# Attention of a graph network: where TensorE issues each batch of ten value steps

**Trace summary.** How to read it: one execution, slowest core, us unless ns; L and a number is a source line. 1 busy time by engine, 2 the same in 40 slices (tenths; PEclk the granted TensorE clock), 3 DMA queues, 4 the chain that set the end, 5 groups by cost and what they waited for, 6 DMA issues and landing times. The chain is left out here.

```text
span 1204.2 us, 19750 instructions
## 1 busy us (share of the span) xinstructions
PE 1061.8 (88%) x6706; PEld 881.6 (73%) x6706; DVE 745.8 (62%) x2360; ACT 582.0 (48%) x1085; POOL 438.1 (36%) x519
## 2 busy tenths in 40 slices
PE   3677898995999999999899499989999999989953
PEld 2455676785778888888698499777888888869842
DVE  5434664621767777777577521076777777757788
ACT  5433213231656666666524223365666666652445
POOL 5446665300434444444112100043444444411304
PEclk9878898998999999999999799999999999999985
DMA  6022230139841212123300452484121212321303
GB/s 135 22 90 73 70 114 25 39 71 216 201 101 35 57 35 56 36 47 108 105 1 22 135 117 55 98 193 106 35 56 36 56 35 46 110 79 23 68 2 86
DMA packets 52295, 90.27 MB, mean 75 GB/s; under 512 B 15714, under 2 KB 34014, under 8 KB 51944
## 3 DMA queue, kind: packets, MB, share of 16 engines
q1 hardware_dynamic: 52200, 89.04, 30.1%
HBM read 36.50 MB, written 21.61 MB: 48 GB/s over the span
## 5 line engine op out<-in xcount | busy, mean ns | idle before, releaser
L966 POOL TENSOR_SCALAR probs<-probs,mass_inv 125x1250 f32<-125x1250 f32 x160 | 211.0, 1319 | 359.1 <-DVE mass_inv L1091 359.1
L986 PE MATMUL banks<-k_stack,q_stack 128*125 128x416 f32 (+1 forms) x960 | 299.0, 398 | 19.4 <-DVEq L1069 14.0
L1082 DVE CUSTOM_DVE_ANT_0 probs<-banks,scores_bias 125x416 f32<-125x416 f32 (+1 forms) x480 | 267.3, 582 | 61.0 <-PE banks L986 56.6
L1000 PE MATMUL banks<-ident,probs 125*125 125x125 f32 x1600 | 259.9, 277 | 7.2 <-DVE probs_t L1073 5.2
L1000 PEld LDWEIGHTS banks<-ident,probs 125*125 125x125 f32 x1600 | 242.6, 188 | 30.2 <-issue 22.7
L1052 ACT ACTIVATE probs<-probs,neg_peak 125x1250 f32<-125x1250 f32 x160 | 213.4, 1334 | 53.4 <-DVE neg_peak L1105 53.4
L1041 ACT ACTIVATE probs_t<-banks 125x500 f32<-125x500 f32 x320 | 152.6, 478 | 115.6 <-PE banks L1000 115.4
L1015 PE MATMUL banks<-probs_t,v_pair 125*64 125x250 f32 x1600 | 186.2, 379 | 0.9 <-ACT probs_t L1041 0.9
L986 PEld LDWEIGHTS banks<-k_stack,q_stack 128*125 128x125 f32 x960 | 147.3, 192 | 47.7 <-issue 27.5
L1015 PEld LDWEIGHTS banks<-probs_t,v_pair 125*64 125x64 f32 x1600 | 107.4, 136 | 54.3 <-ACT probs_t L1041 1.3
L1073 DVE COPY probs_t<-banks 125x500 f32<-125x500 f32 x160 | 108.1, 676 | 56.6 <-PE banks L1000 56.6
(11 more groups left out here) (245 smaller groups left out, 1429.1 us busy)
## 6 DMA issues: line engine op xcount, KB each, us to landing
q_stack<-q_split SPq DMA_DIRECT2D x160, 125.0 KB, 2.3
scores_bias<-edge_bias SPq DMA_DIRECT2D x8, 1171.9 KB
edge_bias<-bias_row SPq DMA_DIRECT2D x10, 585.9 KB
k_stack<-k_hi SPq DMA_DIRECT2D x16, 312.5 KB, 5.4
k_stack<-k_lo SPq DMA_DIRECT2D x16, 312.5 KB, 5.7
resid<-residual SPq DMA_DIRECT2D x2, 2500.0 KB, 9.5
values<-v_stage SPq DMA_DIRECT2D x2, 2400.0 KB
residual<-t SPq DMA_DIRECT2D x4, 625.0 KB, 2.9
```

What stands on the lines that cost most here:

```text
L966: nc.gpsimd.tensor_scalar(probs[:, u % 4, :], probs[:, u % 4, :], mass_inv[:, u % 4:u % 4 + 1], 1.0, ALU.mult, ALU.mult).then_inc(att["pro ...
L986: mm = nc.tensor.matmul(pb[0:NT, t % 5, 0:sn], q_stack[:, n % 2, half, part, tile * NT:(tile + 1) * NT], k_stack[:, head * N + s0:head * N ...
L1000: mm = nc.tensor.transpose(pb[0:NT, 5 + t % 2, j * NT:(j + 1) * NT], probs[:, u % 4, (j0 + j) * NT:(j0 + j + 1) * NT], ident[0:NT, 0:NT])
L1082: nc.vector.tensor_tensor_reduce(out=probs[:, slot % 4, s0:s0 + sn], in0=pb[0:NT, t % 5, 0:sn], in1=scores_bias[:, (n % GROUPS) * GROUP + ...
```

**Timings so far.**

| what | before |
|---|---|
| time, median of 3 runs | 1206.53 us (1205.21 to 1206.63) |
| the profiled execution's own time | 1205.97 us |
| its span | 1204.2 us |
| TensorE busy | 1061.8 us (88%) |
| VectorE busy | 745.8 us (62%) |
| ScalarE busy | 582.0 us (48%) |
| GpSimd busy | 438.1 us (36%) |
| TensorE busy from 400 to 440 us | 40.00 of 40.00 us |
| VectorE, ScalarE, GpSimd busy from 400 to 440 us | 30.56, 26.75, 18.02 us |
| granted TensorE clock from 400 to 440 us | 1.00 of full |
| value steps (L1015), matmul records | 1600, busy 186.2 us |

**Reference program.**

```python
q = ((x @ Wq[l].T + bq[l]) * scaling).reshape(n, H, DH)
k = (x @ Wk[l].T).reshape(n, H, DH)
v = (x @ Wv[l].T).reshape(n, H, DH)
scores = jnp.einsum('ehd,ehd->eh', q[tgt], k[srcidx])
m = jax.ops.segment_max(scores, tgt, num_segments=n)
p = jnp.exp(scores - m[tgt])
s = jax.ops.segment_sum(p, tgt, num_segments=n)
w = p / (s[tgt] + 1e-16)
agg = jax.ops.segment_sum(w[:, :, None] * v[srcidx], tgt, num_segments=n)
```

**Modification.** A batch of value steps is issued one slot later and inside it: between the second score chunk and the second transposes, where it stood at the end of the slot, behind the third transposes. The lag of the batches in slots grows from 7 to 8, and with it the number of slots and the slot in which ScalarE takes the output of a pass, both of which are derived from it.

```diff
-        T_LAG, PV_LAG = 3, 7
+        T_LAG, PV_LAG = 3, 8
...
                         for i in range(3):
                             if slot < UNITS:
                                 scores(slot, i)
+                            if i == 1 and slot >= PV_LAG and piece in PV_BATCHES:
+                                values(n, PV_BATCHES[piece])
                             if 0 <= u < UNITS:
                                 turned(u, i)
-                        if slot >= PV_LAG and piece in PV_BATCHES:
-                            values(n, PV_BATCHES[piece])
```

**Effect.** Change in run time: +2.2%.

| | before | after |
|---|---|---|
| time, median | 1206.58 us (1205.21 to 1208.13, 4 runs) | 1233.78 us (1232.05 to 1235.01, 4 runs) |
| ratio to before, 95% interval | | 1.0224 [1.0206, 1.0242] |
| span of the profiled execution | 1204.2 us | 1230.3 us |
| one round of two units and a batch (start to start of the batch) | 7.04 us (402.50 to 409.54) | 7.36 us (400.13 to 407.49) |

A forecast was written before the change was run, and what follows sets the result against it. TensorE was taken to pace attention; the new loop of 3.33 + 0.12 + 1.65 + 2.26 = 7.36 us, less 0.1 to 0.15, gave about 7.23 us. 80 rounds of 0.18 us add 14 us: 1220 us, range 1207 to 1232.

The forecast's parts named there:

- TensorE paces attention: Attention stage: TensorE is busy for all of the 40 us between 400 and 440 us and sets the pace.
- a unit's first transposes, which then meet the copy in their bank: Unit A's first transposes move earlier and wait for VectorE's copy of B's second transposes; weights load 0.3 us late.
- VectorE no longer waits for ScalarE's exponent: VectorE's 0.44 us wait at 407.82 goes, since the exponent no longer waits behind the batch; the copy ends near 410.03.
- The loop of copy, load, transposes, score, batch and copy: New round from copy A to the next copy A: 3.33 + 0.12 + 1.65 + 2.26 = 7.36 us.
- The edges put at nothing: In the loop sum the moved batch counted 2.26 us, with no term for meeting other work at its new place.
- The give-back: At A's first transposes: a late weight load overlaps less with the score ahead, returning an estimated 0.1 to 0.15 us.
- the way to a faster kernel: Copy ends early enough and the batch starts some 0.1 us a round cheaper behind a score: 1198 us; faster, chance 0.18.
- 80 rounds of 0.18 us: Whole kernel: 1600 value matmul records at 20 per batch make 80 rounds, each 0.18 us longer, 14 us in all.

**Why the prediction was right in its direction and too small.**

The main cause of the slowdown: the batch of value steps had hidden VectorE's copy of the second transposes out of PSUM. Moved behind the next score and first transposes, it leaves those transposes waiting for that copy to empty one of only two banks, which costs 0.29 us in every round of two units. The round went from 7.04 to 7.36 us and the kernel from 1206.6 to 1233.8 us. With a third bank for the transposes, and the batch in its new place, the round took 6.92 us and the kernel 1204.6 us.

The forecast was a round of about 7.23 us and 1220 us in all. Step by step:

- That TensorE paces attention, and that what moves forward are a unit's first transposes, which then meet the copy in their bank: right. Their weights were forecast to load 0.3 us late. They load 0.68 us after the score's start, where it was 0.30 before, so 0.38 us late, and 0.29 us of that are left when the next score starts.
- That VectorE no longer waits for ScalarE's exponent and so starts its copy earlier: right. From the start of one copy to the end of the next were 3.33 us in the forecast and 3.24 in the trace.
- The loop of copy, load, transposes, score, batch and copy was added up to 7.36 us, with 2.26 us for the batch and nothing for its new edges, the places where it now meets other work. Then 0.1 to 0.15 us were taken off, because a late load overlaps less with the score ahead of it, which gave a round of about 7.23 us. **The edges put at nothing are the step that failed.** The give-back came, at 0.09 us: from the load to the next score were 0.46 us (406.48 to 406.94) against 0.55 (412.10 to 412.65). But the edges of the batch took it and more: from the second score to the copy of the second transposes were 1.10 us without the batch (412.65 to 413.75), and 3.55 with it (406.94 to 410.49), which is 0.19 more than 1.10 plus the batch's 2.26. So the round stayed at 7.36 us. That the bare loop had the same figure is chance: 7.36 - 0.09 (chain on VectorE) - 0.01 (load behind the copy) - 0.09 (late load) + 0.19 (edges) gives 7.36.
- Those edges stood in the round before as well, at the batch's old place, with the same 0.19 us: 0.17 ahead of it (it began 0.31 us after the third transposes, 409.23 to 409.54, where a score begins 0.14 us after them, 413.02 to 413.16 in the changed kernel) and 0.02 behind it (0.49 us from the score behind it to the first transposes, where 0.47 is usual). They were saved there, but the saving was no use: it only made TensorE arrive earlier at the bank and wait longer. So the loop grew while TensorE's own work did not.
- That a batch might start some 0.1 us more cheaply behind a long score matmul, the way to a faster kernel: the start did get cheaper, but not the batch. Ahead of it the edge fell from 0.17 to 0.08 us (0.55 us from the score to the batch, where transposes start 0.47 us after a score). Behind it the edge rose from 0.02 to 0.11 us (0.46 us from the transposes to the third score, where 0.35 is usual).
- The sum took 80 rounds of 0.18 us, 14 us. Per layer there are 35 rounds from the first batch to the last one that stands beside scores; 70 times 0.32 is 22.4 us. Another 2.2 us come from a place that the forecast left out: early in each layer TensorE waits for the DMA of a pass's queries, and the batch now stands behind the score that waits instead of ahead of it. The two rounds there take 20.13 us in the first layer and 19.87 in the second, 5.41 and 5.15 above two regular ones, where before they took 18.42 and 18.12, 4.34 and 4.04 above. That is 24.6 of the 26.1 us between the spans; the rest was not followed.

The Trainium skill, "TensorEngine Tiling (Array Packing)", section "Tiling Modes" (Key Properties), states that a change of the tiling mode, other than a change of tile, drains TensorE. The value steps write 64 partitions each, the scores and transposes 125, and the trace agrees as far as it goes: weight loads sit idle 0.28 us ahead of each batch and 0.38 us behind it in the changed kernel. That the mode is the reason was argued, not tested. The Trainium skill, "Perfetto Trace Analysis", section "Identifying Performance Opportunities" (Optimization Strategy), says that the same gap repeating on the engine that should be saturated can mean too few buffers for the next tile; the 0.41 us of idle time ahead of the transposes' load, every 7.36 us, is such a gap, and the third bank took it away.

**What to carry to other kernels.**

Long work in one engine's stream also gives other engines time; before moving it, list whose buffers come free under it, and close the loop from one such release to the next, since the slowest loop and not the sum of an engine's work sets the round. When such a sum is closed, an estimated saving may only be taken off together with an estimate of what the moved work costs at its new edges. A short ring of buffers is worth lengthening where such a wait shows: one bank, taken from the five of the scores, was worth 0.44 us of 7.36 a round with the batch in its new place. What it is worth with the batch in its old place was not tested.

**What was not expected of the hardware.**

An idle stretch of TensorE takes its toll on what comes after. With the batch moved behind the first score of its slot, TensorE waited 4.85 us for the DMA of a pass's queries in the first layer. Behind that wait the granted clock was 0.50 of full (the 1.2 GHz level) from 339 to 343 us, and the 20 value matmul records took 4.13 us, against 2.33 us at full clock. The kernel before fell to the same level behind its shorter wait of 2.81 us: 0.50 from 342 to 344 us, where the two matmuls of a score chunk took 1.04 us instead of 0.62. The mean granted clock of the whole run does not show it: 0.948 with the batch behind the first score, and 0.947 with the batch in its old place in the order and only its lag changed.

The idle time ahead of a weight load was put down to "issue" by the profile in each of these bank waits (0.41 us in the changed kernel, 0.20 with VectorE's copy moved ahead of its score chunk). With a wait on a copy by another engine, a load that starts a constant 0.11 to 0.12 us behind the end of that copy was the better sign than the name.
